# Class counts by position, a moved residual and new instruction orders in an eight-core attention and FFN kernel

## The chip, the cores and the metric

One Trainium2 chip, all 8 cores. Every core runs the same program on its own 64 sequence positions of each of the 4 batch elements, with no traffic between cores. The metric is device time in microseconds (us) of the slowest core. Matrix work is in float32, bfloat16 and fp8.

## What is computed

Two residual layers. In the first, a normalised `x` (layer norm, then an fp8 quantise and dequantise by the global maximum) multiplies a quantised context matrix. The second is a gated FFN:

```python
x = x + einsum('bmk,bkn->bmn', fp8(layernorm(x)), fp8(ctx)) + mask
h = layernorm(x)                       # over the 512 features
h = silu(h_prev * w0 + h * w1)         # h_prev: the previous position (here: batch index)
q, k, v, g = silu(h @ Wq), h @ Wk, h @ Wv, h @ Wg     # 16 heads; q, k rotated
onehot = one_hot(argmax(softmax(v . router)))         # 2 classes for each head
# attention over l = 0..3 positions, only between equal classes,
# each divided by the running count of its own class
o = sum_m (q_l . k_m) * prob_l / count_l * same(l, m) * v_m     # m <= l
o = (o - mean) / sqrt(var + eps)       # for each head
x = x + (silu(g) * o) @ Wout
```

The "sequence" of this attention has only 4 positions (the batch elements), so a position `l` is 64 tokens, and each tile of 128 partitions holds 2 positions on its halves.

## The kernel before, in words

The program is written engine by engine. Each engine has its own list of instructions in a fixed order, and semaphores join them; no scheduler moves anything. Names: PE is TensorE, DVE VectorE, ACT ScalarE, POOL GpSimd, SP the queue that issues most DMAs.

**First half.** All of `x` and `ctx` are loaded (about 13 MB per core with the weights) while DVE, ACT and POOL make means, squares and maxima. The global maxima give the quantisation scales. ACT (`ctx_z_round`) and DVE (`ctx_a_round`, `ctx_c_round`) round the context to fp8 in three parts; PE multiplies them in `attend(t, "a"/"z"/"c")` for tile t = 0, 1. Between these, PE folds the centring of `v` and the router into the weights: `centre_wv(0..7)`, each copied out by ACT's `take_wv`. `keep_warm(n)` is n matmuls of 128x512 with no use but activity. `add_x1(t)` on DVE makes the first layer's output `x1` and its variance (semaphore `s_var2`), POOL's `root(t)` its inverse square root by `pow`, DVE's `normalise(t)` the normalised tile, PE's `turn(t)` transposes it, `tap_here`/`tap_ahead` (ACT) with `conv(t)` (DVE) and `conv_silu(t)` (ACT) make `y`.

**Second half, by position l = 0..3.** PE runs `project_qk(l)`, `project_v(l)`, `project_g(l)`, 16 matmuls each (line 894). ACT copies them out (`take_qk`, `take_v`, `take_gate`). On the path from `v` to the output:

- POOL, `winners(t)`: for both positions of tile t, the sign of the router logit, `same(l, m)` for all pairs, and `count` of equal classes (lines 785 to 796). It ends with one increment of `s_same`.
- DVE: `rotate`, `dots(t)`, then `coefficients(t)`, which waits for `s_same`; `weigh(l)` gives `o` of position l. ACT: `square_o(l)`. DVE: `variance(l)`. POOL: `head_root(l)`, a `pow` of 128x8 (line 779). DVE: `gated` multiplies `o` by the gate, `gate(l)` by the root; the result is `z(l)`.
- PE: `turn_z(l)` transposes `z(l)` (line 927), ACT's `take_z` copies it, and `project_out()` multiplies positions 0 and 1 by `Wout` (line 936). Positions 2 and 3 go through `project_late(l)` in halves (line 942).
- The residual: positions 0 and 1 get `x1` by a DVE addition (`finish`). For positions 2 and 3, PE first multiplies `x1` by an identity into the same PSUM bank (`residual(l)`, line 942 as well), and ACT's `finish_late(l)` only copies the sum out. SP stores each part when its semaphore comes.

PSUM banks are shared by hand: `project_g(0)` and `project_g(1)` both write bank 7, so `project_g(1)` waits until `take_gate(0)` has run. `keep_warm(n, ps_late)` uses bank 3.

Of the kernel before, what the change touches and what calls it, by code (L numbers as in the profile page):

```python
# [11 lines left out]
def xattn_ffn_kernel(nc: bass.Bass, x, ctx, mask, w_qk, w_v_turned, w_g, w_o, c_consts, out):  # L12
# [13 lines left out]
    K = D // P  # L26
    OWN = L // 2
# [17 lines left out]
    with ExitStack() as es:  # L45
        def sb(name, shape, dt=f32):
            return es.enter_context(nc.sbuf_tensor(name, shape, dt))
# [4 lines left out]
        def sem(name):  # L52
            return es.enter_context(nc.semaphore(name))
# [37 lines left out]
        same, dot, coef = (sb(n, [P, PAIRS, HALF_H]) for n in ("same", "dot", "coef"))  # L91
        osq = sb("osq", [P, L, HALF_H, HDV + 1])
# [72 lines left out]
        def tile(t):  # L165
            return slice(2 * t, 2 * t + 2)
# [5 lines left out]
        s_store = sem("s_store")  # L172
# [17 lines left out]
        s_z, s_Z, s_ze, s_E, s_out, s_outL = sem("s_z"), sem("s_Z"), sem("s_ze"), sem("s_E"), sem("s_out"), sem("s_outL")  # L190
# [3 lines left out]
        @block.sync  # L194
        def _(sp):
            def load_x(c):
                at = slice(c * PARTS, (c + 1) * PARTS)
                sp.dma_start(X[:, at, :], x[c]).then_inc(s_x[c], 16)

            def load_ctx(h):  # L200
                for part in range(2 if h == HALVES - 1 else 1):
                    here = slice(part * K * D // 4, K * D // 2 if h < HALVES - 1 else (part + 1) * K * D // 4)
                    at = slice(h % 2 * K * D // 2 + here.start, h % 2 * K * D // 2 + here.stop)
                    sp.dma_start(craw[:, h // 2, at], ctx[h][:, here]).then_inc(s_ctx[h + part], 16)

# [12 lines left out]
            sp.dma_start(Wo[:, :, :], w_o).then_inc(s_wo, 16)  # L218
            sp.wait_ge(s_out, 1)
            sp.dma_start(out[0], res[:, 0, :]).then_inc(s_store, 16)  # L220
            for l in (2, 3):
                sp.wait_ge(s_outL, l - 1)
                at = slice((l - 2) * HALF_V, (l - 1) * HALF_V)
                sp.dma_start(out[1, :, at], res[:, 1, at]).then_inc(s_store, 16)
            sp.wait_ge(s_store, 16 * (OWN + 1))

        @block.scalar
        def _(act):
# [140 lines left out]
            def finish_late(l):  # L369

                act.wait_ge(s_E, l)
                nc.scalar.activation(res[:, 1, (l - 2) * HALF_V:(l - 1) * HALF_V], ps_last[l][:, 0:HALF_V],
                                     ACT.Copy).then_inc(s_outL, 1)

# [11 lines left out]
            nc.scalar.activation(silu_warm[:, :], mhalf[:, 0:1], ACT.Silu)  # L386
# [3 lines left out]
            take_wv(5)  # L390
            tap_here(0, range(K))
# [4 lines left out]
            tap_ahead(0, range(K))  # L396
            tap_here(1, range(0, K // 2))
# [3 lines left out]
            take_v(0)  # L401
            conv_silu(1)
            take_v(1)
            take_qk(1)
            probabilities(0)
            take_gate(0)
            take_qk(2)
            take_qk(3)
            take_v(2)
            square_o(0)  # L410
            square_o(1)
            take_v(3)
            probabilities(1)
            take_gate(1)
            square_o(2)
            take_gate(2)
            take_z(0)
            take_z(1)
            take_gate(3)
            square_o(3)  # L420
            take_z(2)
            take_z(3)
            finish_late(2)
            finish_late(3)

        @block.vector
        def _(dve):
# [9 lines left out]
            nc.vector.memset(count[:, 0, :], 1.0)  # L437
            nc.vector.memset(osq[:, :, :, HDV:], LN_EPS)
# [178 lines left out]
            def coefficients(t):  # L617

                at, here = tile_pairs(t), tile(t)
                dve.wait_ge(s_same, t + 1)  # L620
# [50 lines left out]

            link(round_up(0))
# [12 lines left out]
            add_x1(0)  # L685
            ctx_a_round(3, 0)
            ctx_a_round(2, 1)
            normalise(0)
            ctx_a_round(3, 1)
            ctx_c_round(2)  # L690
            ctx_c_round(3)
            conv(0)
            add_x1(1)
            rotate(0)
            normalise(1)
# [5 lines left out]
            rotate(1)  # L701
            variance(0)
            link(dots(1))
# [3 lines left out]
            gated(0, 2)  # L707
            variance(2)
            gate(0)
            gate(1)  # L710
            weigh(3)
            gated(2, 1)
            variance(3)
# [3 lines left out]
            finish()  # L717

        @block.gpsimd
        def _(pool):  # L720
# [60 lines left out]
            def winners(t):  # L781

                here, at = tile(t), tile_pairs(t)
                pool.wait_ge(s_ve, 2 * t + 2)
                link(nc.gpsimd.tensor_scalar(routes(sign, here), v_routes(here), 0.0, -0.5, ALU.is_lt, ALU.add))
                for l in range(2 * t, 2 * t + 2):
                    ins = nc.gpsimd.tensor_tensor(same[:, pairs(l), :], sign[:, 0:l + 1, :],
                                                  sign[:, l:l + 1, :].broadcast_to([P, l + 1, HALF_H]), ALU.mult)
                link(ins)
                link(nc.gpsimd.tensor_scalar(same[:, at, :], same[:, at, :], 2.0, 0.5, ALU.mult, ALU.add))  # L790
                for l in range(max(1, 2 * t), 2 * t + 2):
                    first = pairs(l).start
                    ins = nc.gpsimd.tensor_tensor(count[:, l, :], same[:, first, :], same[:, first + 1, :], ALU.add)
                    for m in range(2, l + 1):
                        link(ins)
                        ins = nc.gpsimd.tensor_tensor(count[:, l, :], count[:, l, :], same[:, first + m, :], ALU.add)
                ins.then_inc(s_same, 1)
# [3 lines left out]
            winners(0)  # L801
            head_root(0)
            head_root(1)
            winners(1)
# [4 lines left out]
        def _(pe):  # L809
# [130 lines left out]
            def halves_of(l, stationary, moving, start=False, stop=False):  # L940
                for half in range(2):
                    ins = nc.tensor.matmul(ps_last[l][half * TOK:(half + 1) * TOK, 0:HALF_V], stationary,  # L942
                                           moving[:, half * HALF_V:(half + 1) * HALF_V], start=start, stop=stop)
                return ins

            def residual(l):
                pe.wait_ge(s_ge, l)
                halves_of(l, ident[:, side(l)], x1[:, 1, :], start=True)

            def project_late(l):  # L950
                pe.wait_ge(s_ze, l + 1)
                for b in range(K):
                    ins = halves_of(l, zT[:, l, b % 2, b // 2 * TOK:(b // 2 + 1) * TOK], Wo[:, b, :], stop=b == K - 1)
                ins.then_inc(s_E, 1)
# [12 lines left out]
            attend(0, "c")  # L967
            centre_wv(3)
            turn_own(1)
            centre_wv(4)  # L970
            keep_warm(4)
            attend(1, "z", first=True)
            centre_wv(5)
            keep_warm(1)
            turn(0)
            attend(1, "a")
            centre_wv(6)
            centre_wv(7)
# [6 lines left out]
            project_g(0)  # L985
# [3 lines left out]
            project_v(3)  # L989
            project_g(1)  # L990
            project_g(2)
            project_g(3)
            turn_z(0)
            turn_z(1)
            residual(2)
            residual(3)
# [3 lines left out]
            keep_warm(2, ps_late)  # L1000
            turn_z(3)
            project_late(2)
# [60 lines left out]
```

## Time and profile before

| | |
|---|---|
| device time, median of 3 runs | 98.31 us (98.22 to 98.73) |
| device time of the profiled execution | 99.2 us |
| its span, slowest core (core 1) | 97.2 us |
| spans of the 8 cores | 92.8 to 97.2 us |
| PE busy / DVE / ACT / POOL | 68.3 / 64.5 / 51.2 / 24.1 us |
| DMA | 13.32 MB, over by about 43 us |
| granted PE clock, core 1, mean | 0.947 of full |

The span runs from the first to the last instruction of a core; 2.0 us of the profiled execution's device time lie outside it. Shares of busy time are means over a loading half and a computing half with different limits, so they say little here; the stretches and the chain of waits say more.

### The profile page before, as it was taken

The numbers are of one execution on the slowest core, as the hardware profiler recorded it, in microseconds if no ns is written. First come the engines' busy times: TensorE is split into PE (matmuls) and PEld (weight loads), VectorE is DVE, ScalarE is ACT, GpSimd is POOL, SyncE is SP. The second block draws the span as 40 slices with busy tenths as digits, with TensorE's granted clock in tenths as the row PEclk, the third lists the DMA queues.
The fourth block names the chain that finished last, engine by engine and source line by source line (L and its number), as shares of the span: only waits on it lengthen the run. The fifth ranks groups of instructions, "written<-read, shape, count | busy, mean of one in ns | idle before, by whom it ended". The sixth has DMA issues, their size and how long they took to land.

```text
span 97.2 us, 1285 instructions; the slowest of 8 cores (92.8 to 97.2 us)
## 1 busy us (share of the span) xinstructions
PE 68.3 (70%) x430; PEld 35.9 (37%) x430; DVE 64.5 (66%) x131; ACT 51.2 (53%) x124; POOL 24.1 (25%) x52
## 2 busy tenths in 40 slices
PE   0059000079993699889969998999999700999990
PEld 0021000023430335544636675666666300632650
DVE  1008199999999995999999872358684079961200
ACT  2375559699960049999994654761262002410321
POOL 0059003840045060000050020050056811552000
PEclk9999999999999669999999999999999995559999
DMA  2998999999999999920000000000000000000211
GB/s 46 328 270 246 329 320 329 330 362 349 350 257 383 310 307 314 320 94 10 0 0 0 0 0 7 0 0 0 0 7 0 0 0 0 0 0 0 108 54 54
DMA packets 3607, 13.32 MB, mean 137 GB/s; under 512 B 401, under 2 KB 785, under 8 KB 3089
## 3 DMA queue, kind: packets, MB, share of 16 engines
q1 hardware_dynamic: 3456, 13.11, 41.7%
q10 hardware_dynamic: 146, 0.15, 0.5%
q8 instruction: 3, 0.05, 0.2%
q14 instruction: 2, 0.02, 0.1%
HBM read 12.73 MB, written 0.52 MB: 136 GB/s over the span
## 4 chain that ended last, share of the span: by engine, by line
DVE 42%; PE 32%; DMA 11%; issue 5%; POOL 5%; ACT 2%; SPq 1%; DVEq 0%
PE bank L894 13%; DMA X<-in_x 11%; DVE xmax L444 9%; PE bank L942 6%; DVE cmax L453 5%; PE bank L822 5%; PE bank L936 4%; DVE ctx_a L526 4%; DVE ctx_c L532 4%; DVE bst L461 3%; POOL hroot L779 2%; PE bank L927 2%; DVE val L508 1%; DVE hvar L651 1%; POOL ln L731 1%
## 5 line engine op out<-in xcount | busy, mean ns | idle before, releaser
L822 PE MATMUL bank<-ident 128*128 128x512 bf16 x66 | 20.1, 455 | 10.6 <-DMA craw<-in_ctx 10.6
L822 PEld LDWEIGHTS bank<-ident 128*128 128x128 bf16 x66 | 7.3, 114 | 22.7 <-issue 19.0
L779 POOL TENSOR_TENSOR hroot<-hvar,mhalf 128x8 f32<-128x8 f32 x4 | 7.1, 1769 | 13.2 <-DVE hvar L651 13.2
L461 DVE BATCH_NORM_STATS2 bst<-X 128x6 f32<-128x512 f32 x6 | 3.8, 683 | 8.7 <-DMA X<-in_x 8.7
L263 ACT ACTIVATE squares<-X,nmean 128x512 f32<-128x512 f32 x12 | 8.3, 711 | 2.0 <-DVE nmean L467 1.9
L453 DVE TENSOR_REDUCE cmax<-craw 128x1 f32<-128x1024 f32 (+1 forms) x9 | 9.4, 1088 | 0.0
L295 ACT ACTIVATE ctx_z<-craw,sc 128x2048 fp8e4<-128x2048 f32 x4 | 8.0, 2008 | 0.1
L814 PE MATMUL bank<-mask_row,ones 1*64 1x512 f32 x8 | 3.7, 1064 | 5.8 <-DMA mask_row<-in_mask 5.8
L894 PE MATMUL bank<-Wvc,y 128*64 128x264 f32 x64 | 7.7, 386 | 0.0
L894 PE MATMUL bank<-Wqk,y 128*64 128x256 f32 x64 | 7.5, 382 | 0.0
L249 ACT ACTIVATE val<-X 128x512 f32<-128x512 f32 x8 | 5.0, 620 | 4.4 <-DMA X<-in_x 4.3
L894 PE MATMUL bank<-Wg,y 128*64 128x256 f32 x64 | 7.2, 379 | 0.0
L444 DVE TENSOR_REDUCE xmax<-squares 128x2 f32<-128x1024 f32 x6 | 7.1, 1209 | 0.0
L731 POOL TENSOR_TENSOR ln<-ln,mhalf 128x1 f32<-128x1 f32 x2 | 1.8, 914 | 20.0 <-DVE ln L555 20.0
L927 PE MATMUL bank<-consts,craw 128*128 128x128 f32 x8 | 1.9, 354 | 5.5 <-DVE craw L663 5.5
L526 DVE TENSOR_SCALAR ctx_a<-craw,sc 128x1024 fp8e4<-128x1024 f32 x8 | 5.7, 746 | 0.0
L362 ACT ACTIVATE osq<-craw 128x256 f32<-128x256 f32 x4 | 1.5, 412 | 7.9 <-DVE craw L645 7.9
L894 PEld LDWEIGHTS bank<-Wvc,y 128*64 128x64 f32 x64 | 4.8, 137 | 2.3
L894 PEld LDWEIGHTS bank<-Wqk,y 128*64 128x64 f32 x64 | 4.6, 137 | 2.4 <-issue 0.5
L894 PEld LDWEIGHTS bank<-Wg,y 128*64 128x64 f32 x64 | 4.6, 137 | 2.4
L287 ACT ACTIVATE val<-X,nb,rs 128x512 f32<-128x512 f32 x2 | 1.6, 806 | 6.9 <-POOL nb L771 6.9
L859 PE MATMUL bank<-centre,X 128*128 128x132 f32 x32 | 5.3, 292 | 0.0
(122 smaller groups left out, 125.6 us busy)
## 6 DMA issues: line engine op xcount, KB each, us to landing
X<-in_x SPq DMA_DIRECT2D x8, 512.0 KB, 11.6
craw<-in_ctx SPq DMA_DIRECT2D x7, 512.0 KB, 18.1
X<-in_w_v_turned SPq DMA_DIRECT2D x1, 1024.0 KB, 7.4
Wqk<-in_w_qk SPq DMA_DIRECT2D x1, 1024.0 KB, 10.6
Wg<-in_w_g SPq DMA_DIRECT2D x1, 1024.0 KB, 13.0
Wo<-in_w_o SPq DMA_DIRECT2D x1, 1024.0 KB, 15.3
craw<-in_ctx SPq DMA_DIRECT2D x2, 256.0 KB, 17.4
out_rows<-squares SPq DMA_DIRECT2D x1, 256.0 KB, 2.0
```

Of the source, the lines that this page charges most:

```text
L249: ins = nc.scalar.activation(val[:, i, :], X[:, c * PARTS + i, :], ACT.Identity, accum_out=rsum[:, c * PARTS + i:c * PARTS + i + 1])
L263: ins = nc.scalar.activation(square_bufs[c % 3][:, i, :], X[:, c * PARTS + i, :], ACT.Square, bias=nmean[:, at], accum_out=None if c in VE ...
L295: nc.scalar.activation(ctx_z[:, l, :], craw[:, l, :], ACT.Identity, scale=sc[:, 0:1], saturate=True).then_inc(s_ctx_z, 1)
L444: nc.vector.tensor_reduce(xmax[:, c * PARTS:(c + 1) * PARTS], square_bufs[c % 3], AX, ALU.max).then_inc(s_xmax, 1)
L453: return nc.vector.tensor_reduce(cmax[:, h:h + 1], craw[:, min(h // 2, L - 1), at], AX, ALU.max, apply_absolute_value=True)
L461: ins = nc.vector.bn_stats(bst[:, i, :], X[:, c * PARTS + i, :])
L526: nc.vector.tensor_scalar(ctx_a[:, l, at], craw[:, l, at], sc[:, 0:1], 0.5, ALU.mult, ALU.mult, saturate=False).then_inc(s_ctx_a[l], 1)
L779: nc.gpsimd.tensor_tensor(hroot[:, l, :], hvar[:, l, :], mhalf[:, :], ALU.pow).then_inc(s_hroot, 1)
L822: nc.tensor.matmul(bank_[:, :].rearrange("p (k n) -> p k n", k=K), ident16[:, :], ident16[:, :].unsqueeze(1).broadcast_to([P, K, P]), star ...
L859: ins = nc.tensor.matmul(ps_wv[half][:, j * n:(j + 1) * n], Wv_turned[:, b, k * P:(k + 1) * P], centre[:, b, :], start=True, stop=True)
L894: ins = nc.tensor.matmul(ps[half * TOK:(half + 1) * TOK, :], y[:, l // 2, k, side(l)], w(k, half), start=k == 0, stop=k == K - 1)
L942: ins = nc.tensor.matmul(ps_last[l][half * TOK:(half + 1) * TOK, 0:HALF_V], stationary, moving[:, half * HALF_V:(half + 1) * HALF_V], star ...
```

## The change

It touches four things.

1. `winners(t)` becomes `winner(l)`, one call for each position: it waits only for that position's `v`, and each call from l = 1 on increments `s_same`. POOL runs all four ahead of the four `head_root` calls. `coefficients(t)` waits for 2t + 1 increments.
2. The residual of positions 2 and 3 no longer goes through PE. SP copies `x1` of tile 1 by four DMAs from SBUF to SBUF into a new tile `x1_half`, and DVE adds it to the PSUM result in a `finish_late(l)` of its own; ACT's copy goes.
3. PE runs `project_late(2)` ahead of `turn_z(3)`.
4. New orders on all engines, in part with other numbers of `keep_warm`.

```diff
 @sync (SP), behind the weight loads
+sp.wait_ge(s_var2, OWN)
+for l in range(2):
+    for half in range(2):
+        sp.dma_start(x1_half[half * TOK:(half + 1) * TOK, l, :],
+                     x1[side(l), 1, half * HALF_V:(half + 1) * HALF_V]).then_inc(s_x1_half, 16)

 @gpsimd (POOL)
-def winners(t): ...                 # both positions of a tile, one s_same
+def winner(l):
+    at = slice(l, l + 1)
+    pool.wait_ge(s_ve, l + 1)
+    link(nc.gpsimd.tensor_scalar(routes(sign, at), v_routes(at), 0.0, -0.5, ALU.is_lt, ALU.add))
+    if l:
+        first, n = pairs(l).start, l + 1
+        link(nc.gpsimd.tensor_tensor(same[:, pairs(l), :], sign[:, 0:n, :],
+                                     sign[:, at, :].broadcast_to([P, n, HALF_H]), ALU.mult))
+        link(nc.gpsimd.tensor_scalar(same[:, pairs(l), :], same[:, pairs(l), :], 2.0, 0.5, ALU.mult, ALU.add))
+        ins = nc.gpsimd.tensor_tensor(count[:, l, :], same[:, first, :], same[:, first + 1, :], ALU.add)
+        for m in range(2, n):
+            link(ins)
+            ins = nc.gpsimd.tensor_tensor(count[:, l, :], count[:, l, :], same[:, first + m, :], ALU.add)
+        ins.then_inc(s_same, 1)
 root(0) root(1)
-winners(0) head_root(0) head_root(1) winners(1) head_root(2) head_root(3)
+winner(0) winner(1) winner(2) winner(3) head_root(0) ... head_root(3)

 @vector (DVE)
+nc.vector.memset(same[:, 0, :], 1.0)
+def finish_late(l):
+    dve.wait_ge(s_E, l)
+    dve.wait_ge(s_x1_half, 64)
+    nc.vector.tensor_tensor(res[:, 1, (l - 2) * HALF_V:(l - 1) * HALF_V], x1_half[:, l - 2, :],
+                            ps_last[l][:, 0:HALF_V], ALU.add).then_inc(s_out, 1)
-add_x1(0) ctx_a_round(3, 0) ctx_a_round(2, 1) normalise(0) ctx_a_round(3, 1) ctx_c_round(2) ctx_c_round(3)
+add_x1(0) ctx_a_round(2, 1) ctx_c_round(2) normalise(0) ctx_a_round(3, 0) ctx_a_round(3, 1) ctx_c_round(3)
-add_x1(1) rotate(0) normalise(1) conv(1)
+add_x1(1) normalise(1) rotate(0) conv(1)
-rotate(1) variance(0) dots(1) variance(1) coefficients(1) weigh(2)
+rotate(1) dots(1) variance(0) variance(1) coefficients(1) weigh(2)
-gated(0, 2) variance(2) gate(0) gate(1) weigh(3) gated(2, 1) variance(3) gate(2) gated(3, 1) gate(3) finish()
+gated(0, 2) gate(0) variance(2) gate(1) weigh(3) variance(3) gated(2, 1) gate(2) gated(3, 1) gate(3) finish()
+finish_late(2) finish_late(3)

 @scalar (ACT)
-finish_late(l): act copies ps_last[l] to res, s_outL
-take_own(1) silu_warm take_wv(4) scale_late take_wv(5) tap_here(0) ...
+take_own(1) take_wv(4) scale_late take_wv(5) silu_warm tap_here(0) ...
-tap_ahead(0) tap(1) take_v(0) conv_silu(1) take_v(1) take_qk(1) probabilities(0) take_gate(0) take_qk(2)
-take_qk(3) take_v(2) square_o(0) square_o(1) take_v(3) probabilities(1) take_gate(1) square_o(2) take_gate(2)
-take_z(0) take_z(1) take_gate(3) square_o(3) take_z(2) take_z(3) finish_late(2) finish_late(3)
+tap_ahead(0) take_v(0) tap(1) take_qk(1) conv_silu(1) take_v(1) probabilities(0) take_qk(2) square_o(0)
+take_qk(3) take_v(2) take_v(3) probabilities(1) square_o(1) take_gate(0) take_gate(1) square_o(2)
+take_z(0) take_z(1) take_gate(2) square_o(3) take_gate(3) take_z(2) take_z(3)

 @tensor (PE)
-centre_wv(3) turn_own(1) centre_wv(4) keep_warm(4) attend(1,"z") centre_wv(5) keep_warm(1) turn(0)
-attend(1,"a") centre_wv(6) centre_wv(7) attend(1,"c")
+turn_own(1) centre_wv(3) centre_wv(4) keep_warm(2) centre_wv(5) attend(1,"z") centre_wv(6) keep_warm(2)
+centre_wv(7) turn(0) keep_warm(1) attend(1,"a") attend(1,"c")
-qk(0) v(0) turn(1) qk(1) v(1) g(0) qk(2) qk(3) v(2) v(3) g(1) g(2) g(3)
+qk(0) v(0) turn(1) qk(1) v(1) qk(2) qk(3) v(2) v(3) g(0) g(1) g(2) g(3) keep_warm(3, ps_late)
-turn_z(0) turn_z(1) residual(2) residual(3) project_out() keep_warm(1) turn_z(2) keep_warm(2) turn_z(3)
-project_late(2) project_late(3)
+turn_z(0) turn_z(1) project_out() keep_warm(1) turn_z(2) keep_warm(2) project_late(2)
+keep_warm(1) turn_z(3) keep_warm(2) project_late(3)
```

(The orders are written here in one line for each engine; "tap(1)" stands for the four calls on tile 1.)

## Rows read from the trace of the kernel before

**Rows 1.** Cores: span and mean granted PE clock.

```profile
core 1: 97.2 us, clock 0.947
core 3: 95.3 us, clock 0.982
```

**Rows 2.** Stretches, core 1: PE, PEld, DVE, ACT, POOL busy us, granted clock, DMA.

```profile
70.00:77.00 7.00, 7.00 (x66) 4.40 (x62) 3.66 (x8) 2.42 (x8) 4.49 (x6) 1.00 0.01 2
77.00:82.50 5.50, 0.10 (x2) 0.00 (x0) 4.01 (x12) 0.69 (x2) 1.22 (x6) 0.80 0.00 0
84.00:85.50 1.50, 1.50 (x10) 0.84 (x8) 1.45 (x3) 0.67 (x3) 0.01 (x1) 0.50 0.00 0
87.50:90.00 2.50, 2.50 (x14) 0.74 (x11) 0.55 (x2) 0.00 (x0) 0.47 (x1) 1.00 0.00 0
```

**Rows 3.** The chain that ended last, core 1: start us, us, what.

```profile
51.63 2.28 DVE ctx_c L532 x2
...
58.27 0.56 DVE xn L559
...
59.52 10.64 PE bank L894 x96
...
74.21 1.65 POOL hroot L779
...
78.05 0.21 POOL count L796
...
83.67 1.90 PE bank L942 x8
85.57 4.25 PE bank L936 x16
89.82 0.32 PE bank L822
90.14 0.22 PE bank L927 x2
90.36 0.43 PE bank L822 x2
...
91.01 3.63 PE bank L942 x32
...
94.66 0.38 ACT squares L372
```

**Rows 4.** The chain of core 3: `project_out()` alone.

```profile
84.41 3.54 PE bank L936 x16
```

**Rows 5.** Timeline, DVE, core 1; in brackets the idle time before.

```profile
68.95 0.96 DVE L586 TENSOR_TENSOR X<-craw,angles 128x768 f32<-128x768 f32 x1 [1.21 <-ACT craw L341]
...
72.27 0.28 DVE L612 TENSOR_TENSOR X<-craw 128x128 f32<-128x128 f32 x1
...
78.28 0.22 DVE L621 TENSOR_TENSOR dot<-dot,same 128x56 f32<-128x56 f32 x1 [4.15 <-POOL count L796]
...
81.02 0.68 DVE L658 TENSOR_TENSOR craw<-craw 128x512 f32<-128x512 f32 x1
...
82.08 0.76 DVE L663 TENSOR_TENSOR craw<-craw,hroot 128x256 f32<-128x256 f32 x2
...
88.07 0.43 DVE L663 TENSOR_TENSOR craw<-craw,hroot 128x256 f32<-128x256 f32 x1 [1.26 <-POOL hroot L779]
```

**Rows 6.** Timeline, POOL, core 1.

```profile
49.10 1.28 POOL L731 TENSOR_TENSOR ln<-ln,mhalf 128x1 f32<-128x1 f32 x1 [13.35 <-DVE ln L555]
57.01 0.55 POOL L731 TENSOR_TENSOR ln<-ln,mhalf 128x1 f32<-128x1 f32 x1 [6.63 <-DVE ln L555]
71.49 1.91 POOL L779 TENSOR_TENSOR hroot<-hvar,mhalf 128x8 f32<-128x8 f32 x1 [6.22 <-DVE hvar L651]
```

**Rows 7.** Timeline, PE, core 1.

```profile
82.55 1.12 PE L927 MATMUL bank<-consts,craw 128*128 128x128 f32 x4 [5.45 <-DVE craw L663]
```

**Rows 8.** Timeline, ACT, core 1.

```profile
83.28 0.81 ACT L367 ACTIVATE squares<-bank 128x256 f32<-128x256 f32 x2 [1.45 <-PE bank L927]
```

More of the change, by code:

```diff
@@ L221, in _ @@
             for l in (2, 3):
-                sp.wait_ge(s_outL, l - 1)
+                sp.wait_ge(s_out, l)
                 at = slice((l - 2) * HALF_V, (l - 1) * HALF_V)
@@ L385, in _ @@
             take_own(1)
-            nc.scalar.activation(silu_warm[:, :], mhalf[:, 0:1], ACT.Silu)
             take_wv(4)
@@ L390, in _ @@
             take_wv(5)
+            nc.scalar.activation(silu_warm[:, :], mhalf[:, 0:1], ACT.Silu)
             tap_here(0, range(K))
@@ L396, in _ @@
             tap_ahead(0, range(K))
+            take_v(0)
             tap_here(1, range(0, K // 2))
@@ L685, in _ @@
             add_x1(0)
+            ctx_a_round(2, 1)
+            ctx_c_round(2)
+            normalise(0)
             ctx_a_round(3, 0)
-            ctx_a_round(2, 1)
-            normalise(0)
             ctx_a_round(3, 1)
-            ctx_c_round(2)
             ctx_c_round(3)
@@ L693, in _ @@
             add_x1(1)
+            normalise(1)
             rotate(0)
-            normalise(1)
             conv(1)
@@ L701, in _ @@
             rotate(1)
+            link(dots(1))
             variance(0)
-            link(dots(1))
             variance(1)
@@ L707, in _ @@
             gated(0, 2)
+            gate(0)
             variance(2)
-            gate(0)
             gate(1)
             weigh(3)
+            variance(3)
             gated(2, 1)
-            variance(3)
             gate(2)
@@ L717, in _ @@
             finish()
+            finish_late(2)
+            finish_late(3)
         @block.gpsimd
@@ L779, in head_root @@
                 nc.gpsimd.tensor_tensor(hroot[:, l, :], hvar[:, l, :], mhalf[:, :], ALU.pow).then_inc(s_hroot, 1)
[L781 to L792, printed above, removed]
+            def winner(l):
[7 more added lines that the diff above has]
+                    link(nc.gpsimd.tensor_scalar(same[:, pairs(l), :], same[:, pairs(l), :], 2.0, 0.5, ALU.mult, ALU.add))
                     ins = nc.gpsimd.tensor_tensor(count[:, l, :], same[:, first, :], same[:, first + 1, :], ALU.add)
-                    for m in range(2, l + 1):
+                    for m in range(2, n):
                         link(ins)
                         ins = nc.gpsimd.tensor_tensor(count[:, l, :], count[:, l, :], same[:, first + m, :], ALU.add)
-                ins.then_inc(s_same, 1)
+                    ins.then_inc(s_same, 1)
             root(0)
             root(1)
-            winners(0)
+            winner(0)
+            winner(1)
+            winner(2)
+            winner(3)
             head_root(0)
             head_root(1)
-            winners(1)
             head_root(2)
@@ L938, in project_out @@
                 ins.then_inc(s_E, 1)
[L940 to L948, printed above, removed]
             def project_late(l):
                 pe.wait_ge(s_ze, l + 1)
+                pe.wait_ge(s_ge, l)
                 for b in range(K):
-                    ins = halves_of(l, zT[:, l, b % 2, b // 2 * TOK:(b // 2 + 1) * TOK], Wo[:, b, :], stop=b == K - 1)
+                    for half in range(2):
+                        ins = nc.tensor.matmul(ps_last[l][half * TOK:(half + 1) * TOK, 0:HALF_V],
+                                               zT[:, l, b % 2, b // 2 * TOK:(b // 2 + 1) * TOK],
+                                               Wo[:, b, half * HALF_V:(half + 1) * HALF_V], start=b == 0, stop=b == K - 1)
                 ins.then_inc(s_E, 1)
@@ L967, in _ @@
             attend(0, "c")
+            turn_own(1)
             centre_wv(3)
-            turn_own(1)
             centre_wv(4)
-            keep_warm(4)
+            keep_warm(2)
+            centre_wv(5)
             attend(1, "z", first=True)
-            centre_wv(5)
+            centre_wv(6)
+            keep_warm(2)
+            centre_wv(7)
+            turn(0)
             keep_warm(1)
-            turn(0)
             attend(1, "a")
-            centre_wv(6)
-            centre_wv(7)
             attend(1, "c")
@@ L989, in _ @@
             project_v(3)
+            project_g(0)
             project_g(1)
@@ L992, in _ @@
             project_g(3)
+            keep_warm(3, ps_late)
             turn_z(0)
             turn_z(1)
-            residual(2)
-            residual(3)
             project_out()
@@ L1000, in _ @@
             keep_warm(2, ps_late)
+            project_late(2)
+            keep_warm(1, ps_late)
             turn_z(3)
-            project_late(2)
+            keep_warm(2, ps_late)
             project_late(3)
```

27 lines of the change are left out of this document (10 added, 17 removed).

## The prediction

> **What bounds the kernel now.** I read the cores first [rows 1]: core 1 is the slowest at 97.2 us and is the one I work on. The 2 us to the faster core 3 arise ahead of the second half, so they are kept by any change there. Then the chain of waits [rows 3]. What the reader is to see in it is the order of the owners in the second half: PE from 59.52 in an unbroken run of 96 matmuls (six projections in 10.64 us, 1.77 each), then no PE at all, but POOL (a `pow` of 1.65 us, then the class counts until 78.26), DVE until 82.55, and PE again to 94.64. Third, the two waits that this hands on: DVE stood 4.15 us for the last count [rows 5], and PE 5.45 us for `z(0)` [rows 7]. Fourth, the stretches [rows 2]: PE is full to 77.1 (59.52 and ten projections), empty to 82.5, and comes back at a granted clock of 0.50, the 1.2 GHz level; at 87.5 it is at 1.00, 2.4 GHz, again. So the idle time is paid a second time in slow matmuls behind it.
>
> Why was POOL late? `winners(1)` needs only `v(3)`, the seventh projection behind 59.52, done at 71.9 and copied by 72.4, but in POOL's list it stands behind `head_root(1)`, which runs from 74.21 to 75.86 because DVE came to `variance(1)` late. The roots themselves were not wanted before 82 us.
>
> **The change part by part, in span time of core 1.**
>
> *Front, rounding order on DVE.* The same instructions run, one rounding pair now ahead of `normalise(0)`. DVE was full up to the end of `ctx_c` at 53.91 [rows 3], so their sum sets the time at which `attend(1, "c")` may start. `ctx_c_round` twice follows its own input directly, and `normalise(0)` now waits for POOL's `root(0)` behind another instruction. That root took 1.28 us beside two DVE roundings, against 0.55 for the same instruction at 57.01 beside an idle DVE [rows 6]. It ended 0.03 us after the second rounding. If it again ends with the DVE pair, the cost is about nothing; if its work only begins then, it is 0.5 us. I take 0.1 and keep 0 to 0.5. PE's new order, the moved table load (1.28 us, now in ACT's wait for `turn(0)`) and the other `keep_warm` counts lie in front of `attend(1, "a")`, which waits for DVE until 52.8; the nearest to the path is `turn(0)`, about 0.3 us in front of where ACT's copies would delay `conv_silu(0)`. Past that it would count one for one. I take 0.
>
> On that root the Trainium skill (SBUF — State Buffer, two separate sides) says that DVE and GpSimd hold a shared port pair exclusively, for a whole instruction, whoever comes first; a DVE instruction counts when it uses both ports or has two SBUF inputs. The trace agrees for the 1.28 us. By the page alone this part would cost up to 0.5 us instead of 0.1.
>
> *`normalise(1)` ahead of `rotate(0)`.* The root was ready at 57.56 [rows 6], `normalise(1)` began at 58.27 [rows 3] and PE was free 0.26 us ahead of `turn(1)`. Gain 0.26, no more, as PE then still finishes `v(0)`. With the 0.1 above: -0.16, `v(3)` and the rest of PE's queue move on from there. `rotate(0)` is later, but `dots(0)` needs it only at 61.8.
>
> *PE's projections.* `g(0)` goes behind `v(3)`. The six projections behind `turn(1)` are now qk1, v1, qk2, qk3, v2, v3, so `v(3)` ends at 59.36 + 10.64 = 70.00 instead of 71.9. All ten still end at 77.10 - 0.16 = 76.94, plus a new wait: `g(1)` wants bank 7, and `take_gate(0)` (0.38 us, as the copy of the same size [rows 3]) can only start when `g(0)` ends. With 0.09 for two handovers: +0.47. Ends at 77.41. Bounds: 0.4, and 1.0 if ACT's copies and probabilities of tile 1 run past 71.8.
>
> *POOL.* `winner(3)` starts behind the copy of `v(3)`, 70.00 + 0.02 + 0.39, with six instructions. The batch of eight before took 75.86 to 78.26 [rows 3], 0.30 each: ends at 70.45 + 1.8 = 72.25. DVE is about ready then: `weigh(1)` ended at 67.74, and `rotate(1)` began at 68.95, after 1.21 us for ACT's copy of `qk(3)` [rows 5]; that copy now comes one projection, 1.77, earlier. `weigh(1)` itself ends at 67.1, as `winner(1)` has fewer instructions. With `rotate(1)`, `dots(1)` and two variances, 4.8 us, it is 71.9, or 72.5 if `weigh(1)` gains nothing. So `coefficients(1)` starts at 72.25, not 78.28: the 4.15 us wait goes and 1.9 us of DVE and PE time with it. From there to `gated(0, 2)` it was 81.02 - 78.28 = 2.74 [rows 5], hence 75.0. Then `gated`, `gate(0)`, `variance(2)`, `gate(1)`, 1.9 us as before: `z(1)` at 76.9. The roots: `head_root(0)` 72.3 to 74.2, `head_root(1)` to 76.0 by the longest row [rows 6]; `gate(1)` wants it at 76.5. Covered; without that cover the 1.9 us would be in front of `z`.
>
> *So the bound changes.* PE ends its projections at 77.41, then `keep_warm(3)` 0.64 (0.21 each [rows 3]), 78.05. `z(1)` is 1.1 us earlier. PE sets the end from 58.6 on, and `z(2)`, `z(3)` are later links of a chain with room: from `z(1)` to `z(3)` it was 88.50 - 82.84 = 5.66 [rows 5], now some 0.4 more because `variance(3)` waits for ACT's `square_o(3)` behind two `take_z`: `z(3)` at 83.0 against 85.7 wanted.
>
> *Output.* PE was never idle long, so I take full clock. `turn_z` costs 0.22 a piece there [rows 3] against 0.56 at the low level (1.12 for two [rows 7]): 78.05 + 0.26, the two `take_z` 0.81 [rows 8], handover 0.04: `project_out()` starts at 79.16. Before, 1.90 us of residual matmuls lay over that wait; they are gone, the wait of 0.65 is left. `project_out()` 3.54 as on core 3, whose clock was back in time [rows 4], against 4.25 [rows 3]: 82.70. `keep_warm` 0.32 and `turn_z(2)` 0.22: 83.24. `project_late(2)` waits for `take_z(2)`, 0.44, over `keep_warm(2)`'s 0.43: 83.68. Its half of 3.63 is 1.82: 85.50. The split of the two `project_late` costs a second such stop, in place of one for both: 0.21 + 0.22 + 0.44: 86.37, and 1.82: 88.19.
>
> *Residual and stores.* DVE adds at 88.21, 0.42 for 256 columns, priced by half of the 0.81 for two PSUM copies on ACT [rows 8], bounds 0.35 and 0.5; ACT's 0.38 falls. Ends 88.63. What followed the last copy was 97.2 - 95.04 = 2.16: span 90.8. The four DMAs are issued at 57, on SP's queue, where nothing but the stores stands behind them, and are wanted at 85; all 13 MB of loads together took 43 us, these 256 KB have 28. No cost. `finish()` has DVE free at 82.8.
>
> **Sum.** 97.2 - 90.8 = 6.4 us: front 0.16, `g(1)` wait -0.47, then from 77.41 on 11.2 us to the end of PE work instead of 17.54 from 77.10. The profiled execution took 99.2, so it would be 92.8; the median of the runs is 0.9 below its own profiled execution, so 98.31 - 6.4 = **91.9 us**.
>
> **Rivals.**
>
> 1. *The granted clock falls anyway* in the stops at 71.8, 78.5 and 83.2, or in front of `project_out()`. For: after 5.45 us of idle it was 0.50. Against: no new stop is over 0.7 us, and stops of 1 us in the second half left it at 1.00. Price: `project_out()` at 4.3 to 4.7 as on the slower cores, and the turns at twice: 92.8 to 93.6. I give 0.12.
> 2. *DVE and POOL block each other.* Class counts now run beside `rotate(1)` and `dots(1)`, the roots 0 and 1 (3.56 us by their rows) beside `coefficients(1)` and `weigh(2)`. If DVE stood still for the roots, `z(1)` would come at 80.5, 2.4 us behind PE: 94.3. Against: `head_root(0)` ran 71.49 to 73.40 [rows 6], and inside it DVE's product of two SBUF tiles took its plain 0.28 us [rows 5]. The room of 1.1 us takes the rest. 0.07. The page named above would, by its words on two SBUF inputs, put this case first; the row speaks against it.
> 3. *The front loses*: root(0) late by 0.5, or ACT late at `conv_silu(0)`: 92.4. 0.15.
> 4. *Slower.* PE now has no pause from 54.9 to 88. If the chip granted the low level early in this stretch and kept it, a projection would cost 1.77 more. The gain of 6.4 is used up after 3.6 projections; four give 98.6 and all ten behind `turn(1)` 109. For: mean clocks of cores differ (0.947 and 0.982 [rows 1]). Against: from 70 to 77, deep in the run, it was 1.00 [rows 2], on the same work. 0.02. By itself stands what the Trainium skill (TensorE: Matmul & The Clock Gate, part 1) says: with three cores of a die on dense matmuls a current limit takes 13/16 of the clock. No row here shows such a level.
> 5. *The change does not do what it says*, as the counts were not the wait: `coefficients(1)` would wait for the probabilities or `dots(1)`. Then DVE starts at most 1 us later and PE still hides it. 0.02, 92.
>
> My forecast has 0.62. **Range** 90.9 to 93.6: the lower end if the handovers and the tail are cheaper and the compared runs had a `project_out()` of 4.7 (another 0.5) and a front that gains; the upper end takes in rivals 1 and 3. Only rival 2 and 4 are left out. A measurement of this kernel can tell about 0.5% from no change. Faster by more than that 0.96, same 0.01, slower 0.03.
>
> **What would show it.** `coefficients(1)` at 72.3 with a wait of under 0.5 us; the last count ahead of all roots; PE's only wait in the second half longer than 0.5 us in front of `project_out()`; granted clock 1.00 from 77 to 88; `project_out()` 3.5 us; DVE's last addition 0.42. I would be wrong if PE waited for `z(0)`, or if a stretch behind 71 shows a clock under 1.

## The result and the profile after

| | before | changed |
|---|---|---|
| median of the runs | 98.27 us (97.15 to 98.73, 4 runs) | 93.68 us (93.20 to 94.08, 4 runs) |
| profiled execution, device time | 99.2 us | 94.08 us |
| its span, core 1 | 97.2 us | 92.3 us |
| mean granted PE clock, core 1 | 0.947 | 0.982 |

The ratio is 0.9567, with a 95% interval of 0.9466 to 0.9669: 4.3% faster. Repeated with more runs of both kernels it was 0.940 (0.9344 to 0.9456), 93.53 us against 99.33. (The ratios leave out slow executions, those over 1.5% above the fastest of their kernel or with the cores of one die slower at a lower clock; the medians use all.) The forecast was 91.9 us, with a range to 93.6. The direction came as forecast, and so did the new bound and what releases it; the gain was some 4.6 us between the medians instead of 6.4, and the time lies just above the range. The repeat gives 5.8 us, because before was slower there; the changed kernel itself repeated to 0.2 us.

The mean clock of 0.982 on core 1 comes from the loading half, where the granted clock stood at 0.50 from 32.8 to 36.2 us (32.5 to 35.9 us before); behind `turn(1)` it is 1.00.

First the chain of waits of the changed kernel, core 1, from the first layer's end on (start us, us, what), against [rows 3]:

```profile
53.08 1.24 DVE ctx_c L532
...
59.01 0.59 PE bank L895 x4
59.60 12.40 PE bank L903 x112
72.00 0.53 issue
72.53 5.40 PE bank L903 x48
77.93 0.75 PE bank L831 x3
78.68 0.23 PE bank L936 x2
...
78.94 0.67 ACT squares L374 x2
...
79.74 3.65 PE bank L945 x16
83.39 0.32 PE bank L831
83.72 0.22 PE bank L936 x2
83.93 0.43 PE bank L831 x2
84.36 0.04 issue
84.41 1.95 PE bank L955 x16
86.35 0.32 PE bank L831
86.68 0.22 PE bank L936 x2
86.89 0.43 PE bank L831 x2
87.33 0.04 issue
87.37 1.97 PE bank L955 x16
89.34 0.02 issue
89.36 0.42 DVE squares L676
```

POOL and DVE have left the chain behind 59 us: it is PE with two short stops, at 72.00 (the bank that `take_gate(0)` frees) and from 78.91 to 79.74 (`take_z`). The stretches (PE, PEld, DVE, ACT, POOL busy, granted clock, DMA) answer to [rows 2]; the clock is 1.00 from 77.0 to 87.5, where before it was 0.80 in the mean of 77.0 to 82.5 and 0.50 from 84.0 to 85.5:

```profile
77.00:82.50 5.50, 4.88 (x31) 2.35 (x29) 4.04 (x8) 1.51 (x5) 3.49 (x2) 1.00 0.00 0
82.50:87.50 5.00, 4.92 (x33) 2.12 (x31) 1.53 (x3) 0.77 (x2) 0.00 (x0) 1.00 0.14 52
```

On the DVE timeline `coefficients(1)` waits 0.49 us for the last count, not 4.15 [rows 5]; on POOL's timeline, below it, `root(0)` takes 1.88 us, 0.6 more than in [rows 6]:

```profile
72.71 0.22 DVE L621 TENSOR_TENSOR dot<-dot,same 128x56 f32<-128x56 f32 x1 [0.49 <-POOL count L803]
```

```profile
49.26 1.88 POOL L740 TENSOR_TENSOR ln<-ln,mhalf 128x1 f32<-128x1 f32 x1 [13.77 <-DVE ln L555]
```

**A measure finer than the time.** The cores of one execution reach `turn(1)` up to 3.6 us apart (55.26 to 58.87 before), as the loading half differs, and other cores are late in other executions; that is most of the spread of the times. The stretches around it repeat on all eight cores to about 0.04 us as long as the clock stays full (the body of counts_only_again, 0.2 us shorter on two cores, is the one exception); the end of the span varies by 0.1 to 0.3 us. So I read three of them on each core: from the start of `ctx_c_round(0)` to `turn(1)` (front), from `turn(1)` to the start of the last copy or addition (body), and from the end of that to the end of the span (end). The start of `turn(1)` is taken from PE's timeline here; in the changed kernel that is 0.07 us ahead of its place in the chain. All in us:

| kernel | front | body | end | ratio to before (95%) |
|---|---|---|---|---|
| before | 16.23 | 35.06 to 36.29, mean 35.66 | 2.1 | 1 |
| changed | 16.15 | 30.42 | 2.5 | 0.957 (0.947 to 0.967); again 0.940 (0.934 to 0.946) |
| counts_only | 16.23 | 29.90 | 2.5 | 0.945 (0.937 to 0.954); again 0.933 (0.927 to 0.938) |
| counts_split | 16.23 | 36.5 to 37.9 | 2.5 | 1.012 (0.996 to 1.029) |
| counts_back | 16.15 | 35.9 to 37.6 | 2.45 | 1.011 (1.003 to 1.019) |
| residual_only | 16.23 | 35.2 to 36.1 | 2.1 | 0.995 (0.990 to 1.000) |
| residual_back | 16.15 | 30.59 | 2.5 | 0.955 (0.945 to 0.965) |
| front_back | 15.90 | 30.42 | 2.45 | 0.941 (0.935 to 0.947) |
| no_warm3 | 16.15 | 29.82 | 2.5 | 0.949 (0.940 to 0.958) |
| g_bank3 | 16.15 | 29.67 | 2.5 | 0.940 (0.936 to 0.945) |
| no_split | 16.15 | 29.29 | 2.5 | 0.934 (0.928 to 0.940) |
| no_late_warm | 16.15 | 29.48 | 2.5 | 0.936 (0.925 to 0.948) |
| best | 15.90 | 28.05 | 2.5 | 0.915 (0.907 to 0.924) |

Three groups of ratios come from different runs of before: counts_only, counts_back, residual_back and no_warm3; residual_only, front_back, g_bank3 and no_split; counts_split, no_late_warm and best. Between groups they can differ by 1 to 2%, as the two for the changed kernel (0.957 and 0.940) show. Single parts of a few tenths are therefore read from the stretches. The body of before is from one execution; pad_pool and pad_dve below, which do the same from `turn(1)` on, have 35.4 to 37.3.

### The profile page after: what moved, and what is told of

Read it like the earlier page. It is cut to its first block, busy times and chain, and to the rows that moved or that the text cites. A ratio compares the mean times of both kernels' runs of the same rounds, so it can differ in the third digit from the quotient of the medians.

```text
span 92.3 us, 1292 instructions; the slowest of 8 cores (89.1 to 92.3 us)
## 1 busy us (share of the span) xinstructions
PE 66.0 (72%) x428; PEld 35.4 (38%) x428; DVE 65.5 (71%) x134; ACT 50.3 (54%) x122; POOL 25.4 (28%) x54
## 4 chain that ended last, share of the span: by engine, by line
PE 42%; DVE 35%; DMA 11%; issue 5%; POOL 2%; SPq 1%; ACT 1%; DVEq 0%
PE bank L903 23%; DMA X<-in_x 11%; DVE xmax L444 10%; PE bank L831 7%; DVE ctx_a L526 5%; DVE cmax L453 5%; PE bank L955 4%; PE bank L945 4%; DVE ctx_c L532 3%; DVE bst L461 3%; POOL ln L740 2%; DVE val L508 2%; PE bank L885 1%; SPq L199 1%; DVE vpe L488 1%
## 5 line engine op out<-in xcount | busy, mean ns | idle before, releaser
L831 PE MATMUL bank<-ident 128*128 128x512 bf16 x72 | 21.5, 432 | 10.4 <-DMA craw<-in_ctx 10.4
L740 POOL TENSOR_TENSOR ln<-ln,mhalf 128x1 f32<-128x1 f32 x2 | 2.4, 1214 | 20.1 <-DVE ln L555 20.1
L374 ACT ACTIVATE squares<-bank 128x256 f32<-128x256 f32 x4 | 1.4, 382 | 9.1 <-PE bank L936 9.1
L903 PEld LDWEIGHTS bank<-Wg,y 128*64 128x64 f32 x64 | 5.2, 137 | 2.5 <-issue 1.0
L532 DVE TENSOR_SCALAR ctx_c<-ctx_a 128x2048 fp8e4<-128x2048 fp8e4 x4 | 4.8, 1221 | 0.1
```

Source lines behind the costliest of these rows:

```text
L532: nc.vector.tensor_scalar(ctx_c[:, l, :], ctx_a[:, l, :], HW_MAX / 2, -HW_MAX / 2, ALU.min, ALU.max, saturate=False).then_inc(s_ctx_c, 1)
L831: nc.tensor.matmul(bank_[:, :].rearrange("p (k n) -> p k n", k=K), ident16[:, :], ident16[:, :].unsqueeze(1).broadcast_to([P, K, P]), star ...
L903: ins = nc.tensor.matmul(ps[half * TOK:(half + 1) * TOK, :], y[:, l // 2, k, side(l)], w(k, half), start=k == 0, stop=k == K - 1)
```

## The experiments

**The counts alone (counts_only).** The kernel before, with the new `winner(l)` (with the memset and the count of increments that it needs) and its place on POOL, and nothing else.

```diff
 # before.py, POOL
-winners(0) head_root(0) head_root(1) winners(1) head_root(2) head_root(3)
+winner(0) winner(1) winner(2) winner(3) head_root(0) ... head_root(3)
```

> The kernel before with one part of the change: class counts by position, all ahead of the head powers on POOL. Theory (the counts are nearly the whole gain, and the rest of the change gives some back): coefficients(1) starts about 4 us earlier than before, z(1) at 78.75 in span time of core 1, PE waits under 1.5 us for z(0) and keeps full clock, and from turn(1) to the last copy it takes 29.6 us, against 35.1 to 36.3 before and 30.35 with the whole change; with the shorter tail of before the time is 92.2 to 92.8 us, under the changed kernel's 93.7. Rival (the new orders on PE are needed, since v(3) still comes 1.8 us later): PE still stands over 2 us for z(0), the clock falls, and it takes 95.5 us or more.

It took 93.31 us (ratio 0.945), with a body of 29.90 us: the whole gain, and 0.52 us less than the body of the whole change. This is its chain, on a core that reached `turn(1)` 1.3 us earlier than core 1 before:

```profile
72.90 0.21 POOL count L795
...
77.41 0.78 PE bank L928 x4
78.18 1.01 PE bank L943 x8
79.19 3.43 PE bank L937 x16
82.63 0.32 PE bank L823
...
83.84 3.63 PE bank L943 x32
```

The reader is to see the rows at 78.18 and 79.19: at full clock the residual costs 1.01 us, not 1.90 [rows 3], and stands where `take_z` is awaited anyway. PE idles for only 1.59 us ahead of `turn_z(0)`, and the clock stays at 1.00 (the same columns as in [rows 2]):

```profile
77.40:82.60 5.20, 5.20 (x29) 2.09 (x30) 3.98 (x8) 1.41 (x4) 2.97 (x2) 1.00 0.00 0
```

Beside the changed kernel on one chip:

> The changed kernel itself, once more, on the same chip as the next run. Theory: from turn(1) to the last addition 30.42 us again, 0.5 us slower than the counts alone. Rival: the first comparison flattered or hurt it, and the order of the two turns.

> The kernel before with counts by position ahead of all head powers, once more, beside the changed kernel. Theory: 29.90 us from turn(1) to the last copy and 16.23 ahead of it, in all 0.44 us less than the changed kernel, so a ratio to before about 0.005 lower. Rival: equal or slower than the changed kernel.

93.53 us (0.940) against 93.16 us (0.933, 0.927 to 0.938); the bodies are 30.42 and 29.90 again, 29.72 on two of the cores. The order of the two is that of the theory. The intervals of the two ratios overlap at their edges, so the step of 0.44 us rests on the stretches.

**Counts by position in the old place (counts_split, counts_back).** The first is on the kernel before, the second on the changed kernel.

```diff
 # counts_only.py and after.py, POOL
-winner(0) winner(1) winner(2) winner(3) head_root(0) head_root(1) ...
+winner(0) winner(1) head_root(0) head_root(1) winner(2) winner(3) ...
```

> The kernel before with the class counts made position by position, but in the old place, behind the head powers of positions 0 and 1. Theory: the place in POOL's queue is what counts, so the time is that of before within 0.5 us, turn(1) to coefficients(1) 19.3 to 19.5 us. Rival (waiting for each position's own v gives a gain by itself): coefficients(1) at least 1 us earlier. Also open: whether the end of the span behind the last copy is 2.1 us as before or 2.5 us as in every kernel with counts by position so far.

> The changed kernel with the head powers of positions 0 and 1 put back ahead of the counts of positions 2 and 3 on POOL, all else as changed. Theory: coefficients(1) waits for POOL until about 78.8 instead of 72.7, PE stands some 5 us for z(0), the low clock level comes back and the time is 98 to 99.5 us, so the other parts together give nothing. Rival (the other parts carry a gain of their own): 96 to 97 us.

Neither shows a gain: 1.012 and 1.011, 100.08 and 99.56 us. In counts_split `coefficients(1)` even starts 0.7 us later behind `turn(1)` than before, as eleven small instructions instead of nine follow the two head powers. In counts_back it starts at 19.4 us behind `turn(1)`, as before, instead of 13.8, and PE's timeline (slowest core) shows the old picture again, although everything else is as in the changed kernel:

```profile
80.87 1.36 PE L936 MATMUL bank<-consts,craw 128*128 128x128 f32 x4 [3.56 <-DVE craw L663]
82.80 5.53 PE L945 MATMUL bank<-Wo,squares 128*64 128x512 f32 x16 [0.56 <-ACT squares L374]
```

So the split alone gives nothing, and neither do the other parts of the change without the new place. The three `keep_warm` ahead of the wait did not keep the clock up either: `project_out()` took 4.8 to 6.4 us on the eight cores, and on this one the granted clock was at the low level:

```profile
80.80:86.60 5.80, 5.16 (x14) 1.96 (x16) 4.46 (x10) 1.73 (x5) 3.52 (x2) 0.50 0.00 0
```

No run has the new place without the split. An estimate from the rows of before: `v(3)` is copied by 72.4, and the nine instructions of `winners(1)` took 2.42 us (75.84 to 78.26), so `coefficients(1)` would start near 74.8, 0.4 us later than counts_only has it on the same scale (58.87 + 15.55). Most of the gain would then be one of place alone; that is not shown.

**The residual (residual_only, residual_back).** By DMA and DVE on the kernel before; and back on PE and ACT in the changed kernel, with `take_gate(2)` ahead of `take_z(0)`.

```diff
 # before.py
-residual(2) residual(3)        # PE; ACT finish_late
+x1_half by 4 DMAs on SP        # DVE finish_late, start=True in project_late
```

> The kernel before with one part of the change: the residual of positions 2 and 3 copied by DMA and added on DVE, not by PE. The 5.45 us wait for z(0) and the low clock behind it stay. Theory: ahead of project_out() PE's 1.90 us of matmuls at the low level go, but project_out() then waits for take_z, and starts 1.2 to 1.5 us earlier; as PE has worked less by then, it runs longer at the low level and takes 5 to 5.6 us instead of 3.5 to 4.7; in all 0.2 to 1.0 us faster than before. Rival (all 1.9 us come back): 1.9 us faster.

> The changed kernel with the residual of positions 2 and 3 back on PE and its copy on ACT (take_gate(2) moved ahead of take_z(0), since the residual of position 3 waits for it). Theory (moving the residual was worth nothing, as its matmuls lie in the wait for take_z at full clock, and DVE as last engine lengthens the end): from turn(1) to the last copy 30.4 to 30.7 us, but from there to the end of the span 2.16 instead of 2.5; time within 0.3 us of the changed kernel's 93.7. Rival, as predicted: 1.9 us of matmuls were removed from the path, so putting them back costs 0.6 to 1.9 us, 94.3 to 95.6.

residual_only: 98.32 us, ratio 0.995. On PE's timeline of core 5:

```profile
81.86 1.11 PE L936 MATMUL bank<-consts,craw 128*128 128x128 f32 x4 [5.45 <-DVE craw L667]
83.54 5.94 PE L945 MATMUL bank<-Wo,squares 128*64 128x512 f32 x16 [0.56 <-ACT squares L373]
```

`project_out()` starts 1.12 us earlier behind `turn_z(0)` on every core (1.68 instead of 2.80), and then takes 4.9 to 5.9 us instead of 3.7 to 4.9. The mean of the eight cores is 1.05 us longer, so almost nothing is left. What was removed had filled slow time, and `project_out()` now runs in it. The low level also lasted longer here, until 4.3 to 6.3 us behind the start of `turn_z(0)` against 3.1 to 5.5 before; one execution of each cannot tell whether the change does that. residual_back: body 30.59, so taking the residual off PE is worth 0.17 us at full clock. The rival, 0.6 to 1.9 us, is out. The theory that the longer end comes from DVE as the last engine is wrong: residual_back ends with ACT and has 2.5.

**The parts that cost (front_back, no_warm3, g_bank3, no_split, no_late_warm).** Each on the changed kernel:

```diff
 # front_back, DVE
-ctx_a(2,1) ctx_c(2) normalise(0) ctx_a(3,0) ctx_a(3,1) ctx_c(3)
+ctx_a(3,0) ctx_a(2,1) normalise(0) ctx_a(3,1) ctx_c(2) ctx_c(3)
 # no_warm3, PE
-keep_warm(3, ps_late)          # ahead of turn_z(0)
 # g_bank3
-ps_g = (bank[7], bank[7], bank[5], bank[2])
+ps_g = (bank[3], bank[7], bank[5], bank[2])   # project_g(1) no longer waits for take_gate(0)
 # no_split, PE
-turn_z(2) keep_warm(2) project_late(2) keep_warm(1) turn_z(3) keep_warm(2) project_late(3)
+turn_z(2) keep_warm(2) turn_z(3) project_late(2) project_late(3)
 # no_late_warm: all keep_warm behind the projections go
```

> The changed kernel with DVE's rounding order around normalise(0) as before. Theory (ctx_c_round(2) ahead of normalise(0) holds POOL's root(0) for 1.88 us, and each ctx_c waits once for its own input, together 0.26 us): from ctx_c_round(0) to turn(1) 15.9 us instead of 16.15, the rest unchanged at 30.42. Rival (the order is hidden behind PE or ACT): 16.15 stays.

> The changed kernel without the three keep_warm matmuls ahead of turn_z(0). Theory: z(1) is ready at 77.3, PE reaches turn_z at 77.9, and nothing lies over the 0.75 us of the three matmuls; without them the time is 0.6 to 0.75 us shorter, and the granted clock stays at 1.00. Rival: without them the clock falls to the low level in front of project_out(), which then takes 4.3 us or more, and the time is the same or longer.

> The changed kernel with project_g(0) in PSUM bank 3 instead of bank 7, so that project_g(1) does not wait for take_gate(0). Theory: the 0.53 us wait and the drain of about 0.15 us go, turn(1) to turn_z(0) 18.9 to 19.0 us instead of 19.58, and since z(0) is ready at 77.3 nothing takes its place: 0.6 us faster. Rival: z(0) becomes the wait, and under 0.3 us is left.

> The changed kernel with turn_z(2) and turn_z(3) together ahead of project_late(2) and project_late(3), in the order of before, and without the keep_warm pair between them. Theory: one stop (0.32 + 0.22 + 0.47 us, and 0.15 for draining the matmuls twice) less turn_z(3)'s 0.22, so 0.7 to 0.9 us faster: 29.5 to 29.7 us from turn(1) to the last addition instead of 30.42. Rival: z(3) is not ready by 84 us and the gain is lost to that wait.

> The changed kernel without any keep_warm behind the projections, all else as changed. Theory: the three ahead of turn_z(0) and the single ones ahead of turn_z(2) and turn_z(3) lie on the path (0.60 + 0.32 + 0.32), the pairs lie in the wait for take_z: 29.1 to 29.3 us from turn(1) to the last addition, clock 1.00. Rival: they keep the clock up, and without them project_out() or project_late run partly at the low level, 30 us or more.

front_back: 15.90 instead of 16.15 and nothing else moves. `root(0)` takes 1.28 us again, as in [rows 6]:

```profile
47.60 1.28 POOL L740 TENSOR_TENSOR ln<-ln,mhalf 128x1 f32<-128x1 f32 x1 [13.37 <-DVE ln L555]
```

no_warm3 gained 0.60 us.

g_bank3 gained 0.75 us, more than expected: the four gate projections run joined, from 69.80 for 7.08 us, where with the wait they took 1.90, 0.53 (the wait) and 5.40. Beside the wait that is 0.2 us for the split into two batches. A batch that ends in a wait shows such an extra length each time; I call it its drain.

no_split gained 1.13 us, where 0.7 to 0.9 was expected. Its chain shows why:

```profile
83.43 0.22 PE bank L936 x2
83.64 0.43 PE bank L831 x2
84.08 0.22 PE bank L936 x2
84.30 3.63 PE bank L955 x32
```

Both `project_late` take 3.63 us when joined, and 1.95 and 1.97 when split, and the second turn lies in the wait for the first `take_z`. no_late_warm: a body of 29.48, 0.94 us less than the changed kernel instead of the 1.1 to 1.3 expected; without the pairs of `keep_warm`, each turn ends in its own drain (0.39 instead of 0.22), and the wait for `take_z` begins later. The clock stays at 1.00 in the body of all of them, so behind the projections `keep_warm` only costs.

**Together (best).** g_bank3, front_back, no_split, and no `keep_warm` behind the projections.

> What the single edits point to, put together on the changed kernel: project_g(0) in bank 3, no keep_warm behind the projections, turn_z(2) and turn_z(3) together ahead of both project_late, DVE's rounding order as before. Theory (PE alone sets the end from turn(1) on, so the savings add up): 15.9 us from ctx_c_round(0) to turn(1), 27.3 to 27.7 from there to the last addition instead of 30.42, granted clock still 1.00; 3.0 us faster than the changed kernel, about 90.5 us, ratio to before 0.92. Rival: z(0) or z(3) becomes the wait, or the clock falls without the keep_warm matmuls, and under 2 us is left.

90.5 us, ratio 0.915 (0.907 to 0.924); front 15.90, body 28.05 instead of 27.3 to 27.7. On PE's timeline stands most of what is missing, a wait of half a microsecond for `z(3)`:

```profile
77.66 3.65 PE L945 MATMUL bank<-Wo,squares 128*64 128x512 f32 x16 [0.62 <-ACT squares L374]
81.24 0.44 PE L936 MATMUL bank<-consts,craw 128*128 128x128 f32 x2
82.18 0.44 PE L936 MATMUL bank<-consts,craw 128*128 128x128 f32 x2 [0.50 <-DVE craw L663]
82.55 3.67 PE L955 MATMUL bank<-Wo,squares 128*64 128x256 f32 x32
```

PE has come so far forward that DVE and POOL bound it again. It is 2.6 us shorter than the changed kernel in front and body, and the fastest of all.

**The end of the span (pad_pool, pad_dve).** It is 2.1 us before and 2.5 us in every kernel with counts by position, whoever writes last. SP's waits show where (who waited for whom: us, times, longest), before and changed:

```profile
SPq L45 <- DMA out_rows<-squares: 1.4, 1, 1.4
...
SPq L45 <- PEq L45: 0.2, 1, 0.2
```

```profile
SPq L45 <- DMA out_rows<-squares: 1.4, 1, 1.4
...
SPq L45 <- PEq L45: 0.5, 1, 0.5
```

> The kernel before with four small linked instructions of no use on POOL while it waits for x. Theory (the end of the span depends on the length of POOL's list of instructions): the stretch behind the last copy is 2.5 us instead of 2.1 on all cores, nothing else moves. Rival: 2.1 us.

> The kernel before with one more memset on DVE at the start, as the changed kernel has it. Theory of the POOL list: the stretch behind the last copy stays at 2.1 us. Rival (the added DVE instruction lengthens it): 2.5 us.

Both ended in 2.1 us (99.01 and 99.51 us, one execution each). The last store lands as fast; the engines' meeting at the end of the program is 0.3 us longer. Neither four more instructions on POOL nor the added memset does it. What does stays open.

## Why the prediction was wrong

Against the prediction's steps, in the profiled execution of core 1 (forecast 90.8 us of span, measured 92.3):

- **The bound and its release: right.** `coefficients(1)` was to start at 72.25 with a wait under 0.5; it started at 72.71 with 0.49, in a body that started 0.3 later. The last count was not the copy of `v(3)` and six instructions, though: with the 0.3 of shift `winner(3)` was due at 70.7 and began at 70.95, because `winner(2)` was held up on POOL by DVE (last section). The batch from which the prediction took 0.30 us an instruction had nine and not eight, 0.27 each; here it was 0.29. PE set the end from 58.6 on, `z(1)` was ready 0.7 us ahead of the end of PE's projections, the clock stayed at 1.00. counts_only and the two tests with the counts in the old place show that this is the whole gain.
- **Front: 0.08 short.** Taken at a gain of 0.16, it was 0.08. The rounding order cost 0.25 (front_back), inside the bounds of 0 to 0.5 but not the 0.1 that I chose; the other new orders gave 0.33 (16.23 against 15.90) for the 0.26 taken. I assumed that `root(0)` would end with the DVE instruction beside it; it did, but that is now a `ctx_c` of 1.23 us, and each `ctx_c` waits once for its own input. Another 0.15 of shift came from this execution's loading half; no step of the change touches it, and it is chance.
- **PE's body: 0.86 short, the step that failed.** I took each group of matmuls at its share of a joined run (5.17 for the three gates, for instance, from 3.45 us for two projections from start to start). Between stops PE took longer: the three gates took 5.40 instead of 5.17, `keep_warm(3)` 0.75 for 0.64, `project_out()` 3.65 for 3.54, the two `project_late` 3.92 for 3.64, the group between them 1.02 for 0.87 (its single `keep_warm` took 0.32, and I had 0.21), `take_gate(0)`'s wait 0.53 for 0.47. Together with 0.04 at `take_z(2)` that is 0.98, less 0.12 where I was too high (the first seven projections, the two `take_z`).
- **The end: 0.35 short.** I carried the 2.16 us over; it was 2.5. The trace of before does not show it, and its cause is open.
- **From the profiled execution to the median: 0.3 short.** I subtracted 0.9 us because before's profiled execution had been that much over its median. The changed kernel's was 0.4 over; the time outside the span was 1.8 instead of 2.0. A difference of single executions is not a property of the kernel. Without these 0.3 us the time would lie inside the range.

The sum is 0.08 + 0.15 + 0.86 + 0.35 = 1.4 of the 1.5 us in the span (the rest is the 0.07 us at the start of `turn(1)` in the chain), and 0.3 outside. In the prediction's own sum line 11.2 us reaches to the end of DVE's addition, but 17.54 only to the end of PE's work; to the copy's end it was 17.94, and with that the 6.4 is right.

Of the rivals, the clock did not fall in the body of any kernel in which PE's longest stop there was 1.6 us or less. (The "stops of 1 us" that the prediction held against this rival were at most 0.78 us on core 1; and its four slow projections come to 99.0 us, not 98.6.) Rival 4, a low level in the long run of matmuls, did not come in the changed kernel: on core 1 PE was busy for 28.8 of the 30 us from 59 to 89, at 1.00. DVE was not held by the roots: `weigh(2)`'s three instructions took their usual 1.8 us beside 3.49 us of `pow`. The opposite happened on a small scale, as POOL's class counts were held by DVE.

What the prediction left unasked is what the smaller parts are worth once the clock is full. The 1.9 us of residual matmuls had already been halved by the first part, and they lay over the wait behind them. The split of the two `project_late`, never priced against the order of before, cost 1.13 us with its fillers (no_split). That the whole change is 0.44 us slower than its first part is no step of the forecast at all.

## What to carry to other kernels

Price each part of a change in the state that the other parts create: a stretch of slow matmuls behind an idle engine shrinks by half when the idle time goes, and what seemed worth removing there no longer is. Take each batch of matmuls that ends in a wait at the length that such a batch has in a trace (here 0.1 to 0.2 us more than its share). Filler matmuls are worth a test without them: here they only cost where the stops were short, and three of them did not keep the clock up ahead of a stop of 3.6 us. Where several small orders change with one large one, measure the large one alone: here it was better than the whole.

## What was not expected of the hardware

- An instruction of POOL may last as long as DVE's neighbour. The same `pow` of 128x1 took 0.55 us beside an idle DVE, 1.28 us beside two roundings that ended 1.24 us after it began, and 1.88 us beside one rounding and a `ctx_c` that ended 1.84 us after it began; each time it ended within 0.04 us of the DVE work. This agrees with the exclusive port pair of the Trainium skill (SBUF — State Buffer, two separate sides).
- The words of the Trainium skill (same section) on two SBUF inputs hold here for POOL's small instructions, and for `pow` in part. On the changed kernel's core 1 the first instruction of `winner(1)` took 0.24 us beside an idle DVE, and the same of `winner(2)` 0.65 us beside a DVE product of two SBUF tiles; it ended 0.10 us after that product:

```profile
63.85 0.24 POOL L794 TENSOR_SCALAR sign<-craw 128x8 f32<-128x8 f32 x1 [4.06 <-ACT craw L352]
...
69.01 0.65 POOL L794 TENSOR_SCALAR sign<-craw 128x8 f32<-128x8 f32 x1 [4.04 <-ACT craw L352]
```

```profile
69.00 1.03 DVE L601 TENSOR_TENSOR X<-craw 128x384 f32<-128x384 f32 x2
```

In counts_only two such instructions took 0.65 and 0.39 us and stand in the chain. The `pow` of 128x8 took 1.65 us beside an idle DVE and 1.67 to 1.91 us beside such products, more where it began inside one. But it outlasted several of them, and DVE's products took their plain lengths inside it; for these the lock of a whole instruction does not hold.
- After 3.6 to 6.2 us without matmuls the clock came back at the low level, and `project_out()` took anything from 3.7 to 6.4 us on the cores of these executions; after 1.6 us it stayed at full, and took 3.60 or 3.65 us on all of them (3.43 as the chain counts it, where the residual's matmuls run into it).
- The granted clock has a third value here. In pad_pool, pad_dve and counts_split it fell on all 24 cores from 1.00 to 0.81 between 88.8 and 94.2 us, behind the low stretch, with PE back at work. Core 1 of pad_pool, while PE came back, and at the end of its work:

```profile
80.50:87.00 6.50, 5.93 (x20) 2.62 (x22) 4.95 (x11) 1.46 (x4) 3.52 (x2) 0.50 0.00 0
90.50:94.00 3.50, 3.50 (x30) 2.20 (x28) 0.00 (x0) 0.60 (x2) 0.00 (x0) 0.81 0.23 87
```

There the body without `project_out()` took 31.4 to 32.1 us in the two pad runs, against 31.3 to 31.4 on the cores of before, so this level costs up to 0.8 us; counts_split's 36.5 to 37.9 holds some of it too. No other kept trace shows this value, neither that of before nor any kernel with short stops. In the repeat most cores of before had a mean clock near 0.95, as the pad runs on the same chip, where the profiled execution of before had 0.963 to 0.982 on seven of eight. So this value is the likely reason why before was slower there, and the ratio 0.940; no trace of those runs was kept, and it is not shown. What sets it off is open: 0.81 is the 13/16 that the prediction names under rival 4, and its condition there, three busy cores of a die, was met in the changed kernel as well, which stayed at 1.00.
